# A second value bank in PSUM, and one chunk of h kept in fp32, in a pre-norm attention and ternary feed-forward layer

### What does this kernel compute?

```python
x = L0_attn_x                                           # (8, 512, 128)
xn = layernorm(x)
q, k, v = split(xn @ W.T + b, 3)
attn = softmax(q @ k.T / 128, axis=1)                   # over the query axis
x = x + attn @ v
h = gelu(ternary_linear(layernorm(x), w_up))            # 512 features
x = x + ternary_linear(h, w_down)
# ternary_linear(x, w): x / (rms(x) + 1e-8), times w rounded to -1, 0, 1
```

### What was edited?

In the first half the values of a group go to psV or to psQ in turn, so their projection waits for the rests of v of two groups earlier; the four maxima move from psQ to a tile of SBUF. In the second half the fourth chunk of h is written by GELU to an fp32 tile in SBUF and is no longer split. Its share of the squares and of the down projection is computed on TensorE in fp32; the squares of that chunk get 32 columns of their own, so the masked sum runs over 96 columns instead of 64. The calls of the fourth head on ScalarE and of the fourth rest on VectorE are gone.

```diff
...
     P_SPLIT = TILES - 1
+    H_SPLIT = FC - 1
     BLOCK = 32
...
         tern_half = sb("tern_half", [P, F], F16)
+        tern_whole = sb("tern_whole", [P, P])
...
-        h_both = sb("h_both", [P, 2, FC, 2, TOKENS], F16)
+        h_both = sb("h_both", [P, 2, H_SPLIT, 2, TOKENS], F16)
+        h_whole = sb("h_whole", [P, 2, TOKENS])
         h_hi, h_lo = h_both[:, :, :, 0, :], h_both[:, :, :, 1, :]
-        on_diag = sb("on_diag", [P, TILES, 2 * BLOCK])
-        block_diag = sb("block_diag", [P, 2 * BLOCK])
+        SQ = 3 * BLOCK
+        on_diag = sb("on_diag", [P, TILES, SQ])
+        block_diag = sb("block_diag", [P, SQ])
         meansq = sb("meansq", [P, TILES])
...
         psW = psQ
-        nmax = psQ[:, 8:8 + TILES]
+        nmax = sb("nmax", [P, TILES])
...
+        def value_bank(n):
+            return psV if n % 2 == 0 else psQ[:, :].rearrange("p (t d) -> p t d", t=TILES)
         def down_bank(s):
...
                 for t in range(P_SPLIT):
-                    nc.scalar.activation(v_hi[:, s % 2, t, :], psV[:, t, :], ACT.Copy, scale=rsums[:, t:t + 1])
-                nc.scalar.activation(v_s[:, s % 2, P_SPLIT, :], psV[:, P_SPLIT, :], ACT.Copy,
+                    nc.scalar.activation(v_hi[:, s % 2, t, :], value_bank(s)[:, t, :], ACT.Copy, scale=rsums[:, t:t + 1])
+                nc.scalar.activation(v_s[:, s % 2, P_SPLIT, :], value_bank(s)[:, P_SPLIT, :], ACT.Copy,
                                      scale=rsums[:, P_SPLIT:TILES]).then_inc(vhi_ready, 1)
             def gelu(s, c):
-                act.wait_ge(up_done, 4 * (s - A_END) + c + 1)
-                nc.scalar.activation(psS[c][:, :], psS[c][:, :], ACT.Gelu, scale=1.0 / S_N).then_inc(gelu_done, 1)
+                g = s - A_END
+                act.wait_ge(up_done, 4 * g + c + 1)
+                if c == H_SPLIT and g >= 2:
+                    act.wait_ge(down_done, g - 1)
+                out = psS[c][:, :] if c < H_SPLIT else h_whole[:, s % 2, :]
+                nc.scalar.activation(out, psS[c][:, :], ACT.Gelu, scale=1.0 / S_N).then_inc(gelu_done, 1)
...
                 h_head(s, 2)
-                h_head(s, 3)
...
                 pool.wait_ge(tern_ready, 2)
-                nc.gpsimd.tensor_scalar(tern_half[:, :], tern[:, 1, :], 0.5, 1.0, ALU.mult,
+                nc.gpsimd.tensor_scalar(tern_half[:, :], tern[:, 1, :], 0.5, 1.0, ALU.mult, ALU.mult)
+                nc.gpsimd.tensor_scalar(tern_whole[:, :], tern[:, 1, H_SPLIT * P:], 0.5, 1.0, ALU.mult,
                                         ALU.mult).then_inc(half_ready, 1)
...
                 nc.vector.scalar_tensor_tensor(
-                    out=v_s[:, s % 2, :, :], in0=psV[:, :, :], scalar=S_V * S_P / (S_N * S_W),
+                    out=v_s[:, s % 2, :, :], in0=value_bank(s)[:, :, :], scalar=S_V * S_P / (S_N * S_W),
                     in1=rsums[:, :].unsqueeze(2).to_broadcast([P, TILES, D]),
...
                 g = s - A_END
-                dve.wait_ge(hhi_ready, 4 * g + c + 1)
+                dve.wait_ge(hhi_ready, H_SPLIT * g + c + 1)
                 if g >= 2:
...
                     last = nc.vector.scalar_tensor_tensor(
-                        out=on_diag[:, t, :], in0=psQ[:, t * 2 * BLOCK:(t + 1) * 2 * BLOCK], scalar=S_H**-2 / F,
+                        out=on_diag[:, t, :], in0=psQ[:, t * SQ:(t + 1) * SQ], scalar=S_H**-2 / F,
                         in1=block_diag[:, :], op0=ALU.mult, op1=ALU.mult, accum_out=meansq[:, t:t + 1])
...
                 nc.vector.tensor_copy(block_diag[:, BLOCK:2 * BLOCK], block_diag[:, 0:BLOCK])
+                nc.vector.tensor_scalar(block_diag[:, 2 * BLOCK:SQ], block_diag[:, 0:BLOCK], S_H**2, None, ALU.mult)
...
             combine_stats(A_END + 5)
-            h_rest(A_END + 1, 3)
             norm_reciprocal(A_END + 4)
...
             def project_values(n):
-                if n == 1:
+                if n == 2:
                     pe.wait_ge(vs_ready, 1)
-                elif n >= 2:
-                    pe.wait_ge(vlo_ready, splits(n - 1))
+                elif n >= 3:
+                    pe.wait_ge(vlo_ready, splits(n - 2))
+                out = value_bank(n)
                 for t in range(TILES):
                     hi = xT_hi[:, n % 2, t * P:(t + 1) * P]
                     lo = xT_lo[:, n % 2, t * P:(t + 1) * P]
-                    nc.tensor.matmul(psV[:, t, :], hi, wv_hi[:, :], start=True, stop=False)
-                    nc.tensor.matmul(psV[:, t, :], hi, wv_lo[:, :], start=False, stop=False)
-                    last = nc.tensor.matmul(psV[:, t, :], lo, wv_hi[:, :], start=False, stop=True)
+                    nc.tensor.matmul(out[:, t, :], hi, wv_hi[:, :], start=True, stop=False)
+                    nc.tensor.matmul(out[:, t, :], hi, wv_lo[:, :], start=False, stop=False)
+                    last = nc.tensor.matmul(out[:, t, :], lo, wv_hi[:, :], start=False, stop=True)
                 last.then_inc(v_done, 1)
...
                 for c in range(FC):
-                    if g >= 1:
-                        pe.wait_ge(hlo_ready, 4 * (g - 1) + c + 1)
+                    if g >= 1 and c < H_SPLIT:
+                        pe.wait_ge(hlo_ready, H_SPLIT * (g - 1) + c + 1)
+                    elif g >= 1:
+                        pe.wait_ge(gelu_done, FC * g)
                     else:
...
                                      stop=True).then_inc(up_done, 1)
             def block_squares(bank, slot, s, c, t):
+                col = slot * SQ
                 for b in range(P // BLOCK):
                     rows = slice(b * BLOCK, (b + 1) * BLOCK)
                     tok = slice(t * P + b * BLOCK, t * P + (b + 1) * BLOCK)
-                    last = nc.tensor.matmul(bank[rows, slot * 2 * BLOCK:(slot + 1) * 2 * BLOCK], h_hi[:, s % 2, c, tok],
-                                            h_both[:, s % 2, c, :, tok], start=(c == 0), stop=(c == FC - 1),
-                                            tile_position=(0, b * BLOCK))
+                    if c < H_SPLIT:
+                        last = nc.tensor.matmul(bank[rows, col:col + 2 * BLOCK], h_hi[:, s % 2, c, tok],
+                                                h_both[:, s % 2, c, :, tok], start=(c == 0), stop=(c == H_SPLIT - 1),
+                                                tile_position=(0, b * BLOCK))
+                    else:
+                        last = nc.tensor.matmul(bank[rows, col + 2 * BLOCK:col + SQ], h_whole[:, s % 2, tok],
+                                                h_whole[:, s % 2, tok], start=True, stop=True,
+                                                tile_position=(0, b * BLOCK))
                 return last
             def sum_squares(s):
                 g = s - A_END
-                pe.wait_ge(hlo_ready, FC * (g + 1))
+                pe.wait_ge(hlo_ready, H_SPLIT * (g + 1))
+                pe.wait_ge(gelu_done, FC * (g + 1))
                 if g >= 1:
                     pe.wait_ge(meansq_ready, g)
+                else:
+                    pe.wait_ge(vs_ready, 2)
                 for t in range(TILES):
...
                 for t in range(TILES):
-                    for c in range(FC):
+                    for c in range(H_SPLIT):
                         hi = h_hi[:, s % 2, c, t * P:(t + 1) * P]
                         lo = h_lo[:, s % 2, c, t * P:(t + 1) * P]
                         nc.tensor.matmul(out[:, t, :], hi, tern[:, 1, c * P:(c + 1) * P], start=(c == 0), stop=False)
-                        last = nc.tensor.matmul(out[:, t, :], lo, tern_half[:, c * P:(c + 1) * P],
-                                                start=False, stop=(c == FC - 1))
+                        nc.tensor.matmul(out[:, t, :], lo, tern_half[:, c * P:(c + 1) * P], start=False, stop=False)
+                    last = nc.tensor.matmul(out[:, t, :], h_whole[:, s % 2, t * P:(t + 1) * P], tern_whole[:, :],
+                                            start=False, stop=True)
                     if s == B_END - 1 and t == 1:
...
-                pe.wait_ge(hlo_ready, FC * (GROUPS - 1) + c + 1)
+                if c < H_SPLIT:
+                    pe.wait_ge(hlo_ready, H_SPLIT * (GROUPS - 1) + c + 1)
+                else:
+                    pe.wait_ge(gelu_done, FC * GROUPS)
                 for t in tiles:
                     if c == 0 and t == 3:
                         pe.wait_ge(meansq_ready, GROUPS - 1)
                     if c == 0 and t == 2:
-                        pe.wait_ge(hlo_ready, FC * (GROUPS - 1) + 2)
+                        pe.wait_ge(hlo_ready, H_SPLIT * (GROUPS - 1) + 2)
                     last = block_squares(last_gram[t], 0, B_END - 1, c, t)
...
```

More of the change, by code:

```diff
@@ L761, in v_rest @@
                 for t in range(P_SPLIT):
-                    last = nc.vector.scalar_tensor_tensor(out=v_lo[:, s % 2, t, :], in0=psV[:, t, :],
+                    last = nc.vector.scalar_tensor_tensor(out=v_lo[:, s % 2, t, :], in0=value_bank(s)[:, t, :],
```

(5 more changed lines are left out.)

### Where does the old version spend its time?

The page is one execution under the profiler, slowest core; times in us unless marked ns, Lnnn a source line. Parts: engine busy times, 40 slices in busy tenths (PEclk is TensorE's granted clock), DMA queues, the critical chain, the costliest instruction groups (busy, mean ns, idle before and its releaser), DMA issues.

```text
span 121.9 us, 3965 instructions
## 1 busy us (share of the span) xinstructions
PE 110.3 (90%) x1467; PEld 76.2 (62%) x1467; DVE 110.9 (91%) x427; ACT 93.0 (76%) x214; POOL 87.2 (72%) x147
## 2 busy tenths in 40 slices
PE   4899999999999999999999987999598989699770
PEld 1264457949769487694876955595467657383760
DVE  2899999889799997999979999899999999899992
ACT  4436893988979989799797997959477989499600
POOL 2186708979799697998999959798989547803340
PEclk9999999999999999999999999999999999999997
DMA  3996000000000000000000000000202022020204
GB/s 92 276 318 239 3 0 5 0 0 3 5 0 0 0 8 0 0 3 0 5 0 0 0 0 0 5 0 5 91 5 86 5 86 83 8 86 8 91 18 155
DMA packets 3186, 5.16 MB, mean 42 GB/s; under 512 B 480, under 2 KB 1120, under 8 KB 3168
## 3 DMA queue, kind: packets, MB, share of 16 engines
q1 hardware_dynamic: 2880, 4.79, 11.8%
q10 hardware_dynamic: 288, 0.13, 0.4%
HBM read 2.82 MB, written 2.10 MB: 40 GB/s over the span
## 4 chain that ended last, share of the span: by engine, by line
DVE 36%; ACT 19%; POOL 17%; issue 16%; PE 8%; DMA 2%; DVEq 0%; POOLq 0%
ACT prob L376 14%; DVE psQ L735 7%; POOL xn L505 5%; DVE h_both L786 5%; POOL root L493 4%; POOL rms L527 3%; DVE v_lo L762 3%; DVE xT_lo L711 3%; DMA x<-in_x 2%; ACT p_hi L382 2%; DVE x L813 2%; ACT xT_hi L361 2%; PE psS L1011 2%; DVE x L769 2%; DVE bn L680 2%
## 5 line engine op out<-in xcount | busy, mean ns | idle before, releaser
L505 POOL TENSOR_SCALAR xn<-x,nmean,rstd 128x128 f32<-128x128 f32 x58 | 26.0, 462 | 4.3 <-DVE rstd L779 3.7
L376 ACT ACTIVATE prob<-psS,nbias,scl 128x512 f32<-128x512 f32 x32 | 24.6, 775 | 2.1 <-DVE nbias L740 2.0
L511 POOL TENSOR_TENSOR p_lo<-prob,p_hi 128x512 f16<-128x512 f32 x18 | 20.8, 1160 | 3.6 <-ACT p_hi L382 3.6
L735 DVE TENSOR_REDUCE psQ<-psS 128x1 f32<-128x512 f32 x32 | 21.2, 687 | 0.0
L786 DVE SCALAR_TENSOR_TENSOR h_both<-h_both,psS 128x512 f16<-128x512 f16 x32 | 20.5, 678 | 0.1
L395 ACT ACTIVATE psS<-psS 128x512 f32<-128x512 f32 x32 | 17.9, 591 | 1.3 <-PE psS L1135 1.2
L402 ACT ACTIVATE h_both<-psS 128x512 f16<-128x512 f32 x32 | 17.6, 616 | 0.0
L493 POOL TENSOR_TENSOR root<-mv,p_half 128x8 f32<-128x8 f32 x8 | 13.1, 1642 | 0.7
L1134 PE MATMUL psS<-xT_hi,tern 128*128 128x512 f16 x32 | 12.2, 382 | 1.3 <-DVE h_both L786 1.3
L1098 PE MATMUL psO<-v_hi,p_hi 128*128 128x128 f16 x72 | 13.3, 219 | 0.0
L1099 PE MATMUL psO<-v_lo,p_hi 128*128 128x128 f16 x72 | 13.3, 219 | 0.0
(11 more groups left out here) (173 smaller groups left out, 316.3 us busy)
## 6 DMA issues: line engine op xcount, KB each, us to landing
x<-in_x SPq DMA_DIRECT2D x7, 256.0 KB, 5.8
out<-x SPq DMA_DIRECT2D x7, 256.0 KB, 2.1
ffn_w<-in_w_up_t SPq DMA_DIRECT2D x1, 256.0 KB, 4.3
ffn_w<-in_w_down_t SPq DMA_DIRECT2D x1, 256.0 KB, 4.7
out<-x SPq DMA_DIRECT2D x2, 128.0 KB, 1.7
w_nat<-in_w SPq DMA_DIRECT2D x1, 192.0 KB, 3.0
x<-in_x ACTq DMA_DIRECT2D x1, 128.0 KB, 3.0
x<-in_x SPq DMA_DIRECT2D x1, 128.0 KB, 2.8
```

The lines of the kernel that those rows point to most:

```text
L376: nc.scalar.activation(prob[:, s % 2, j, :], psS[j][:, :], ACT.Exp, bias=nbias[:, j:j + 1], scale=scl[:, EXP_SCALE:EXP_SCALE + 1], accum_o ...
L505: last = nc.gpsimd.tensor_scalar(xn[:, n % 2, t * D:(t + 1) * D], x[:, n % GROUPS, t * D:(t + 1) * D], nmean[:, u, t:t + 1], rstd[:, u, t: ...
L511: nc.gpsimd.tensor_tensor(p_lo[:, s % 2, j, :], prob[:, s % 2, j, :], p_hi[:, s % 2, j, :], ALU.subtract).then_inc(plo_pool, 1)
L735: nc.vector.tensor_reduce(nmax[:, j:j + 1], psS[j][:, :], AX.X, ALU.max, negate=True).then_inc(max_done, 1)
```

### How long did it take before?

| what | value |
|---|---|
| time, median of 3 runs | 123.79 us (123.53 to 123.94) |
| profiled execution: time | 124.06 us |
| its span in the trace | 121.9 us |
| TensorE (PE) busy | 110.3 us, 90% |
| VectorE (DVE) busy | 110.9 us, 91% |
| ScalarE (ACT) busy | 93.0 us, 76% |
| GpSimd (POOL) busy | 87.2 us, 72% |
| mean granted TensorE clock | 0.993 |
| first half: starts of the heads of x in the chain of waits | 24.89, 32.56, 40.23 us |
| second half: starts of the root of the mean square on GpSimd | 88.27, 93.56, 99.16, 105.07, 109.77, 114.64 us |

### Faster or slower?

Slower: a run takes 3.0% more time than it did.

The changed kernel takes 127.22 us (median of 4 runs, 126.85 to 128.5) beside 123.80 us before: a ratio of 1.0297, 95% interval 1.0221 to 1.0373. It is 3.4 us slower. All times and ratios are of fast runs (of seven later runs of the kernel before a slow one, 125.1 us, is left out), and the ratios are taken over all of these runs, so that they differ a little from those of two medians. The span of the profiled execution is 125.6 us, against 121.9 us before, and the granted clock of TensorE is 1.0.

A forecast was written before the change was run, and what follows sets the result against it. The prediction took the ScalarE and VectorE loop to bound the first half, and TensorE, at about 5.5 us a group, the second. Sum: 123.8 - 0.5 (maxima) - 0.6 (turn) + 0.4 = 123.1 us, range 121.3 to 125.0.

The forecast's parts named there:

- The bounding loop of the first half: First half: a loop through ScalarE and VectorE, without TensorE, sets the group time of about 7.67 us.
- The step that failed first: First half: with maxima in SBUF, bias and two maxima lose 0.05 to 0.1 us a group, about 0.5 us in all.
- The gain of 0.6 us at the turn: Turn into the second half: VectorE alone is busy there, so one rest of h less gains 0.6 us.
- The six periods: Second half: TensorE bounds at about 5.5 us; early periods gain or hold, last two lose 0.6 each, even within 0.5 us.
- the +0.4 us of the prediction's sum: Last term of the sum to 123.1 us, added after the gains of 0.5 and 0.6 us, its source not named.
- The fp32 prices: Second half, TensorE: fp32 products add 0.6 us a group to the down projection, squares gain some 0.1 to 0.3 us.
- The end: End of the kernel: a missing rest and a longer last down projection cancel.
- The prediction's price for the other side: Second half: if fp32 squares don't run four at a time, TensorE's period reaches 6 us, time 125.8; slower overall 0.30.

### Why was the prediction wrong?

The main cause of the outcome is the bias instruction of the first half. The change moves the four maxima from PSUM to SBUF. The bias then reads and writes SBUF alone, and in four groups it waits for a 1.16 us subtraction on GpSimd, 0.79 us or more in place of 0.22. It lies on the loop of VectorE and ScalarE that sets the period, which goes from 7.67 to 8.23 us. With this one tile moved in the kernel before, the time was 126.14 us beside 123.80; with the bias in a form that also writes a sum, which takes 0.22 us beside the same subtraction, the changed kernel fell from 127.22 to 124.96 us. The smaller cause is the fp32 work of TensorE in the last groups: with the second half of the change alone the time was 124.89 us, 1.1 us over the kernel before.

- **The bounding loop of the first half** was named rightly: head of x, rest, maximum, rests of v, maximum, bias, exponentials. That TensorE is not on it held too: the second value bank removed 2.9 us of TensorE's waits, and the kernel took 124.96 us with it and 124.89 without it, both times with a bias that GpSimd did not hold up.
- **The step that failed first** is that the maxima in SBUF make the bias and the maxima cheaper, 0.5 us in all. The maxima did get shorter by 0.012 us each (687 to 675 ns, mean), but the bias took 0.23 us even where nothing held it, not less than its 0.22, and 0.79 to 0.83 us in four groups: the first half lost 2.3 us where 0.5 were to be gained. The sum asked how long the instruction takes by itself and not what runs on GpSimd at that moment. The trace of before had the answer's half: the subtraction ran from 43.18 to 44.34 us, the bias started at 43.57.
- **The gain of 0.6 us at the turn** into the second half is the other step that failed. The prediction took VectorE as the bound there. Up to the first normalised x on GpSimd at the turn, the kernel with the second half of the change alone took as long as the kernel before (48.43 and 48.41 us from an early head of x on). From there to the first root of the mean square it is 9.71 us before (73.30 to 83.01) and 9.94 after (75.84 to 85.78), 0.2 us more. The chain of waits of the kernel after runs from about 76 to 91 us through normalised x and roots on GpSimd, with a new 0.3 us instruction for the fp32 weights in it, so a rest less on VectorE shortens nothing.
- **The six periods** from that root on must be the +0.4 us of the prediction's sum, which it does not derive: with the last two longer by 0.6 us each, the four ahead had to gain 0.8 us together. The six took 32.28 us in place of 31.63. The last two, where the chain of waits runs mostly through TensorE, took 10.54 us in place of 9.57, a loss of 1.0 us, near the forecast; the four ahead took 21.74 in place of 22.06, a gain of 0.3 us only.
- **The fp32 prices** were right: the down projection of a group went from 1.80 us (108.06 to 109.86) to 2.46 us (110.79 to 113.25) where 0.6 us more were forecast, and the squares went from 0.62 to 0.80 us (93.43 to 94.23), inside the forecast rise of 0.1 to 0.3. TensorE's periods from 91 us on came to 5.73, 5.52 and 5.52 us, from transposes to transposes, where 5.5 was forecast. But TensorE is not the only bound of the four early periods: in a run whose down projections took two fp16 products in place of each fp32 one, the stretch from the turn to the root behind GpSimd's last normalised x shrank by 0.13 us only, from 31.68 to 31.55. The chain through GpSimd takes as long by itself, and TensorE at 5.52 us just keeps up with it.
- **The end**, where "a missing rest and a longer last down projection cancel", took 0.3 us more: 7.5 us from the last of those roots in place of 7.3. Together with the last two periods that is 18.08 us in place of 16.87, in which the chain of waits runs through TensorE but for 2.8 us on ScalarE and VectorE. At the fp16 price of the down projections this took 17.23. What makes up the remaining 0.36 us was not measured by itself; the fp32 squares are one candidate.

The prediction's price for the other side, 125.8 us, rested on fp32 squares that don't run side by side; they cost 0.18 us a group more and not over 0.5, and the time ended above it for a reason that was not in the list.

### What carries over to other kernels?

Moving a small operand from PSUM to SBUF need not be a saving on VectorE: look at what GpSimd runs beside each instruction that would then touch SBUF alone, and at whether it lies on the loop that sets the period. Here 16 bytes a partition cost 2.3 us. And when work moves off one engine, cut the trace at instructions that all versions share: a stretch that doesn't move names another bound, and a new price shows up where that bound ends, here in the last two groups.

### What was unexpected of the hardware?

Not every GpSimd instruction holds the bias up. In the kernel after, this instruction of 128x2 elements on VectorE, which reads and writes SBUF, took 0.79 to 0.83 us beside a subtraction of 128x512 on GpSimd and ended with it, but only 0.30 and 0.23 us beside two other GpSimd instructions that had started before it and ran on long after it (timeline of the kernel after, two places):

```profile
21.84 1.56 POOL L529 TENSOR_SCALAR t_lt<-ffn_w,scl 128x512 f16<-128x512 f32 x1
22.24 0.30 DVE L754 TENSOR_SCALAR nbias<-nmax,scl 128x2 f32<-128x2 f32 x1
...
55.42 1.64 POOL L506 TENSOR_TENSOR root<-mv,p_half 128x8 f32<-128x8 f32 x1
55.44 0.23 DVE L754 TENSOR_SCALAR nbias<-nmax,scl 128x2 f32<-128x2 f32 x1
```

The comparison of 128x512 ran until 23.40 us and the power of 128x8 until 57.06, while the bias was done at 22.54 and 55.67. The power had started only 0.02 us earlier, so of that pair it is not sure which came first; the comparison had started 0.40 us earlier. What in a GpSimd instruction holds the other engine, its two inputs of 512 elements or how it goes through them, these runs don't tell.
